# Keys and values of the second mixer in the gap between two loops, four gather slots, a reordered edge softmax

### What is the reference?

```python
# graph attention, layer 1
h = h_dir * h_mag
scores = h[src] @ a_s + h[tgt] @ a_t
mx = jnp.maximum(segment_max(scores, tgt, N), -1e9)
ex = jnp.exp(scores - mx[tgt])
agg = segment_sum(h[src] * (ex / (segment_sum(ex, tgt, N)[tgt] + 1e-10))[:, None], tgt, N)
# mixer, layer 1: 4 heads of 32
qkv = x @ W_qkv
k = softmax(k, axis=nodes)
context = einsum('bhld,bhle->bhde', k, v)
out = einsum('bhde,bhld->bhle', context, q * scale) @ W_out + b_out
# then 8 experts on every node (top 2 of 8 have weight), x + sum of w_e * expert_e
```

### Which lines change?

Four things. The first loop computes only the three score columns; keys and values are computed in the gap from the stored normalized x2, pair by pair, with a running maximum and a rescaled sum. The gathers of h have four slots (two pairs) in place of two, and the gap gathers two pairs. The last loop sums both tiles of pair j+2 in the body of pair j, and it is unrolled by two; on VectorE the maxima of the second tile stand before x3. The subtraction reads the shift from PSUM and writes the weights in the order of the matmul, and the exponential works on that in place; the widening copy on ScalarE is gone. A block for a rare case (more edges than slots) is moved, and the exponent is clamped at 1000.

```diff
# first loop, TensorE (VectorE and ScalarE no longer wait for or copy keys and values)
-                def keys_values(p):
+                def scores(p):
                     wait(pe, b_x2T, p + 1)
-                    for k in range(KD):
-                        pe.matmul(ps[6][:, 0:TP], wqkv1[:, k, HID1:2 * HID1], x2T[:, k, :],
-                                  start=(k == 0), stop=(k == KD - 1))
-                    for u in range(2):
-                        for k in range(KD):
-                            pe.matmul(ps[6][0:T, TP + u * HID1:TP + u * HID1 + HID1],
...
# gap, TensorE
+                def keys_values(p):
+                    pe.wait_ge(m_load[p % X_SLOTS], 16 * (p // X_SLOTS + 1))
+                    wait(pe, m_e, p - 1)
+                    wait(pe, m_v, p - 1)
+                    x = x_slots[p % X_SLOTS]
+                    for k in range(KD):
+                        pe.matmul(kv_bank(p)[:, 0:TP], wqkv1[:, k, HID1:2 * HID1], x[:, k, :],
+                                  start=(k == 0), stop=(k == KD - 1))
+                    for u in range(2):
+                        for k in range(KD):
+                            last = pe.matmul(kv_bank(p)[0:T, 256 + u * HID1:256 + (u + 1) * HID1],
+                                             x[:, k, u * T:u * T + T], wqkv1[:, k, 2 * HID1:3 * HID1],
+                                             start=(k == 0), stop=(k == KD - 1))
+                    last.then_inc(m_kv, 1)
...
+                for s in range(PAIRS + 2):
+                    if s < PAIRS:
+                        keys_values(s)
+                    if 0 <= s - 1 < PAIRS:
+                        turn(s - 1)
+                    if s >= 2:
+                        add(s - 2)
# gap, VectorE: k_run = max(k_run, max of this pair's keys); ctx_sum = ctx_sum * exp(old - new) + part
# gap, GpSimd
-                gather_h(pool, 0)
-                for u in range(2):
-                    wait_apart(pool, c_rows[u], 16 * CH)
+                gather_h(pool, 0, 0, 0)
+                gather_h(pool, 1, 1, 0)
# gathers
-                wait(pool, c_agg, t - 1)
-                wait(pool, c_rows[u], 16 * CH * i)
+                slot = 2 * odd + u
+                wait(pool, c_agg, t - 3)
+                wait(pool, c_rows[slot], 16 * CH * half)
# last loop, TensorE body
-                    if front:
-                        weighted_sums(j + 1, 1)
...
                         if e == 3 and ahead:
-                            weighted_sums(j + 2, 0)
+                            weighted_sums(j + 2, 0, odd)
+                            turn_max(j + 2, 1)
...
                         if e == 4 and ahead:
-                            turn_max(j + 2, 1)
-                        if e == 5 and ahead:
                             shift_row(j + 2, 1)
+                        if e == EX - 1 and ahead:
+                            weighted_sums(j + 2, 1, odd)
# last loop, ScalarE
-                def widen(i, u):
-                    t = 2 * i + u
-                    wait(act, c_row, t + 1)
-                    wait(act, c_P, t)
-                    act.copy(edge_base, col(ps[3][:, P:P + T], CH)).then_inc(c_wide, 1)
-
                 def edge_exp(i, u):
                     t = 2 * i + u
                     wait(act, c_P, t + 1)
-                    wait(act, c_agg, t - 1)
-                    act.activation(edge_p[:, u, :, :], edge[:, u, :, :].rearrange("p d c -> p c d"), ACT.Exp,
+                    act.activation(edge_p[:, u, :, :], edge_p[:, u, :, :], ACT.Exp,
                                    bias=bits[:, 0:1], scale=LN2).then_inc(c_E, 1)
...
                     if ahead:
-                        widen(j + 2, 1)
+                        edge_exp(j + 2, 1)
                     if front:
                         router_exp(j + 1)
                         hand_on(j + 1)
-                    if ahead:
-                        edge_exp(j + 2, 1)
# last loop, VectorE
-                    wait(dve, c_wide, t + 1)
-                    dve.tensor_tensor(edge[:, u, :, :], edge[:, u, :, :], edge_base, ALU.subtract).then_inc(c_P, 1)
+                    wait(dve, c_row, t + 1)
+                    wait(dve, c_agg, t - 1)
+                    dve.tensor_tensor(edge_p[:, u, :, :], edge[:, u, :, :].rearrange("p d c -> p c d"),
+                                      mid(ps[3][:, P:P + T], CH), ALU.subtract).then_inc(c_P, 1)
...
                     add_expert(j, 2)
+                    if ahead:
+                        one_hot(j + 2, 1)
+                        maxima(j + 2, 1, odd, half)
                     if front:
                         x3(j + 1)
                     add_expert(j, 3)
                     if ahead:
-                        one_hot(j + 2, 1)
-                        maxima(j + 2, 1)
+                        shift(j + 2, 1)
                     add_expert(j, 4)
-                    if ahead:
-                        shift(j + 2, 1)
                     if front:
                         router(j + 1)
+                    if ahead:
+                        edge_weights(j + 2, 1)
                     add_expert(j, 5)
                     if front:
                         shares(j + 1)
                     add_expert(j, 6)
-                    if ahead:
-                        edge_weights(j + 2, 1)
                     add_expert(j, 7)
```

More of the change, by code:

```diff
@@ L56 @@
 EDGE_BITS = 14
+EXPONENT_CAP = 1000.0
 ROW16 = D + 1
@@ L220, in gps_kernel @@
         bnt = kT_all[:, 3700:3700 + 64].rearrange("p (l v n) -> p l v n", l=2, v=2)
[L221 to L225, removed]
+        dst_all = v_all[0:T, :][:, 0:850].bitcast(I32)
+        dstf = v_all[0:T, :][:, 900:985]
+        cnt = v_all[0:T, :][:, 1000:1050]
+        startf = v_all[0:T, :][0:1, 1100:1150]
+        starti = v_all[0:T, :][0:1, 1200:1250].bitcast(I32)
         dstw = kT_all[:, 4450:4450 + NT * CH].bitcast(I32)
@@ L1291, in _ @@
                 pipeline(pe, body)
-                for stage in (turn_x2, keys_values, raw_h):
+                for stage in (turn_x2, scores, raw_h):
                     stage(LAST)
@@ new lines, in gps_kernel @@
+        ctx_sum = wo_flat[:, 2300:2300 + HID1 + 1]
+        ctxs = wo_flat[:, 2440:2440 + P]
+        ctxT = wo_flat[:, 2570:2570 + P]
+        g1 = wo_flat[:, 2700:2700 + D]
+        k_max, k_run, k_neg, k_old = (wo_flat[:, n:n + 3] for n in (3000, 3003, 3006, 3009))
+        k_inv = wo_flat[:, 3012:3013]
+        x_slots = [h1, h2, uT, uTf, hnT, x2T]
+        c_x = again(b_x)
+        c_xT = again(b_xT)
+        c_base = again(b_base)
+        c_idx = again(b_idx)
+        c_rows = [sem("c_rows_gathered_0"), sem("c_rows_gathered_1"), sem("c_rows_gathered_2"),
+                  sem("c_rows_gathered_3")]
@@ new lines, in gps_kernel @@
+        c_hot = again(b_hot)
+        c_xb = again(b_xb)
+        c_hk = again(b_seg)
+        c_V = again(b_cnt)
+        c_vm = again(b_router)
+        c_vT = again(b_mag)
+        c_chain = again(b_hn)
+        c_dg = again(b_hnTp)
+        c_row = again(b_hnT)
+        c_E = again(b_lin)
+        c_P = again(b_x1)
+        c_agg = again(b_xf)
+        c_se = again(b_norm)
+        c_hc = again(b_nb)
+        c_ss = again(b_u)
+        c_ball = again(b_uTp)
+        c_th = again(b_uT)
+        c_lin = again(b_lg)
@@ new lines, in gps_kernel @@
+        c_x3 = again(b_zs)
+        c_norm = again(b_w)
+        c_nb = again(b_wE)
+        c_u = again(b_wTp)
+        c_uTp = again(b_wT)
+        c_uT = again(b_bo)
+        c_lg = again(b_A)
+        c_zs = again(b_h1)
+        c_e = again(b_B)
+        c_top = again(b_h2)
+        c_w = again(b_Y)
+        c_w2 = again(b_acc)
+        c_wTp = again(b_x2s)
+        c_wT = again(b_normp)
+        c_b2 = again(b_nbp)
+        c_A = again(b_up)
+        c_g = again(b_x2Tp)
+        c_Y = again(b_x2T)
@@ new lines, in gps_kernel @@
+        c_acc = again(b_x2Ts)
+        c_out = again(b_hr)
+        c_in = again(b_s1)
+        c_wE = again(b_in)
+        again(b_hv)
+        rows16 = [ring16[:, 0, :, 0:2 * ROW1], ring16[:, 1, :, 0:2 * ROW1]] \
+            + [t[:, 0:CH * ROW1].bitcast(F16).rearrange("p (c d) -> p c d", c=CH) for t in (kT_all, v_all)]
+        low_all = v_all[0:T, 6200:6200 + NT]
+        edge_iota = kT_all[:, 4650:4650 + CH * T // 2].bitcast(F16).rearrange("p (d c) -> p d c", c=CH)
+        edge_p = wo_flat[:, 0:CH * T].bitcast(F16).rearrange("p (u c d) -> p u c d", u=2, c=CH)
@@ new lines, in gps_kernel @@
+        edge = hot_flat[:, :].rearrange("p (u d c) -> p u d c", u=2, c=CH)
+        BALL_NORM = ROOT_STEPS + 2
+        BALL_STEPS = ROOT_STEPS + 10
+        TOP_STEPS = 18
+        m_load = [sem(f"m_x_loaded_{n}") for n in range(X_SLOTS)]
+        m_kv = sem("m_keys_values")
+        m_max = sem("m_running_max_steps")
+        m_e = sem("m_k_exp")
+        m_old = sem("m_rescale_exp")
+        m_v = sem("m_v_copied")
+        m_t = sem("m_k_turned")
+        m_c = sem("m_k_turned_copied")
```

(198 more changed lines are left out.)

230 lines of the change are left out of this document (24 added, 206 removed).

### What did one profiled run look like?

The page is one execution under the profiler, slowest core; times in us unless marked ns, Lnnn a source line. Parts: engine busy times, 40 slices in busy tenths (PEclk is TensorE's granted clock), DMA queues, the critical chain, the costliest instruction groups (busy, mean ns, idle before and its releaser), DMA issues. The chain is left out here.

```text
span 3553.7 us, 50456 instructions
## 1 busy us (share of the span) xinstructions
PE 3010.9 (85%) x14540; PEld 2495.7 (70%) x14540; DVE 2138.2 (60%) x6109; ACT 1368.1 (38%) x2271; POOL 1976.9 (56%) x2088
## 2 busy tenths in 40 slices
PE   3898799999999999999998637777878777777788
PEld 2554588888888888888887636666767676767676
DVE  4767656566565656666553345666666666666664
ACT  2553133333333333333333134454544444444442
POOL 1233656666565656656530356666666666767650
PEclk7999899999999999999999568899999898999999
DMA  4345433333333333333320323333333333333330
GB/s 140 95 117 176 129 100 113 114 108 110 106 113 105 114 106 112 116 105 109 108 68 30 118 80 100 99 100 99 100 102 98 98 101 95 105 92 107 96 91 9
DMA packets 227546, 362.75 MB, mean 102 GB/s; under 512 B 48621, under 2 KB 169505, under 8 KB 227486
## 3 DMA queue, kind: packets, MB, share of 16 engines
q0 software_dynamic: 86400, 236.97, 24.0%
q1 hardware_dynamic: 138576, 122.51, 11.7%
q10 hardware_dynamic: 2510, 2.56, 0.2%
HBM read 304.20 MB, written 57.70 MB: 102 GB/s over the span
## 5 line engine op out<-in xcount | busy, mean ns | idle before, releaser
L415 POOL DMA_INDIRECT ring<-xtab,idx x900 | 941.7, 1046 | 270.2 <-issue 269.6
L1700 POOL DMA_INDIRECT ring<-htab,idx x900 | 897.6, 997 | 267.2 <-issue 266.9
L1361 ACT ACTIVATE h<-ps,bn 128x250 f32<-128x250 f32 x800 | 400.8, 555 | 906.4 <-PE ps L1157 721.6
L2097 PE MATMUL ps<-W,h 128*125 128x256 f32 x1600 | 406.9, 403 | 1.0 <-ACT h L2188 1.0
L2078 PE MATMUL ps<-uT,W 128*128 128x250 f32 x1600 | 373.9, 379 | 29.3 <-ACT uT L2175 29.3
L1157 PE MATMUL ps<-h,W 128*128 128x250 f32 x1600 | 372.6, 375 | 18.6 <-ACT h L1361 18.6
L1285 PE MATMUL ps<-Wo,h 128*125 128x256 f32 x1600 | 380.2, 380 | 3.7 <-ACT h L1361 1.2
L1157 PE MATMUL ps<-uT,W 128*128 128x250 f32 x1600 | 379.5, 380 | 1.8 <-ACT h L1361 1.8
L2078 PEld LDWEIGHTS ps<-uT,W 128*128 128x128 f32 x1600 | 304.9, 193 | 74.5 <-issue 36.9
L2097 PEld LDWEIGHTS ps<-W,h 128*125 128x125 f32 x1600 | 315.3, 204 | 48.7 <-ACT h L2188 1.4
L1157 PEld LDWEIGHTS ps<-h,W 128*128 128x128 f32 x1600 | 301.6, 190 | 58.6 <-issue 25.2
(11 more groups left out here) (350 smaller groups left out, 4469.9 us busy)
## 6 DMA issues: line engine op xcount, KB each, us to landing
ring<-xtab,idx POOLq DMA_INDIRECT x900
ring<-htab,idx POOLq DMA_INDIRECT x900, 2.8
htab<-hrow SPq DMA_DIRECT2D x25, 252.0 KB
htab<-h SPq DMA_DIRECT2D x25, 252.0 KB
xtab<-Wo SPq DMA_DIRECT2D x25, 250.0 KB
nslow_d<-zeros SPq DMA_DIRECT2D x25, 250.0 KB
base<-nslow_d SPq DMA_DIRECT2D x25, 250.0 KB
xin<-in_x SPq DMA_DIRECT2D x25, 250.0 KB
```

The costliest lines, as they stand in the source:

```text
L415: pool.indirect_dma_start(ring16[:, u, c, 0:2 * D], None, xtab, bass.IndirectOffsetOnAxis(ap=idx[:, u, c:c + 1], axis=0)).then_inc(b_rows[ ...
L1361: act.activation(target[:, m, :], ps[bank][:, m * D:m * D + TP], ACT.Relu, bias=bn[:, layer, 1, 2 * e + m:2 * e + m + 1], scale=bn[:, laye ...
L1700: pool.indirect_dma_start(ring16[:, u, c, 0:2 * ROW1], None, htab16, bass.IndirectOffsetOnAxis(ap=idx[:, u, c:c + 1], axis=0)).then_inc(c_ ...
L2097: last = pe.matmul(ps[4 + e % 2][0:T, u * D:u * D + D], src[:, k, u * T:u * T + T], W2[:, e, k, :], start=(k == 0), stop=(k == KD - 1))
```

### How fast was the old version?

| what | us |
|---|---|
| time, median of 3 | 3558.07 |
| profiled execution, its own time | 3555.55 |
| its span | 3553.7 |
| TensorE / VectorE / ScalarE / GpSimd busy | 3010.9 / 2138.2 / 1368.1 / 1976.9 |
| gap: start of the first gap instruction to the end of the context sums | 1968.4 to 2030.6 |
| last loop, one pair (bias matmul of one pair to that of the next) | 2722.57 to 2780.61 |
| last loop, VectorE, one tile: one-hot, score column, product, maximum (mean) | 1.32, 0.24, 1.33, 2.50 |
| last loop, VectorE, one tile: subtraction (mean) | 1.32 |
| last loop, ScalarE, one tile: widening copy, exponential (mean) | 2.03, 4.32 |
| last loop, waits of 15 to 16 pairs: wT, xn, rows of h | 96.1, 80.9, 8.5 |

### What was expected?

TensorE was taken to bound the first loop (busy 393 of 400 us), the chain from biases to x3 to lengthen last-loop pairs. 3558 - 43 + 20 - 8 + 70 is about 3597 us; forecast 3590, range 3525 to 3640.

### What happened to the run time?

Change in run time: +0.5%.

After the change the kernel takes 3575.47 us (median of 5 runs, 3575.16 to 3576.1), 0.5% more than before: the ratio is 1.005, with a 95% interval of 1.0039 to 1.0061. The profiled execution has a span of 3573.7 us, 20.0 us more than before.

A forecast was written before the change was run, and what follows sets the result against it.

The forecast's parts named there:

- Keys and values out of the first loop: First layer's expert loop: 1.71 us of TensorE work leaves each of 25 pairs, about 43 us less.
- The context sums in the gap: Gap: 25 steps of about 2.7 us at full clock, plus first load, about 80 us against 62, 20 us more.
- The gather of pair 1 in the gap: Start of the last loop: this gather no longer delays the first pair, about 8 us less.
- The last loop: Last loop, 58 us a pair: about 3 us more a pair, 70 us in 23 pairs.
- The maxima: Last loop, VectorE: second tile's maxima, 5.4 us, come before x3 on the chain from biases to x3.
- The stretch from x3 to the end of the biases: Last loop: TensorE's 6.45 us wait for wT goes, 4 us of weighted sums enter; some 3 us a pair won.
- The subtraction and the exponential: Last loop: strided read moves to the subtraction, 3.0 us more; exponential falls from 4.3 to about 2 us, 2.3 less.
- The way to the faster side: Subtraction 2.5 us and full TensorE clock in the gap: last loop only about 20 us more, near 3545 us; faster 0.27.

### Why was the prediction right in its sign, and how its errors cancelled?

The forecast was 3590 us, slower (its own terms add up to 3597 us); 3575.5 us was measured, against 3558.1 us before. The main cause of the measured outcome: the change shortens the first loop by 42.5 us, and two places where work was put take more than that back. With the second tile's maxima behind x3 again (x3 is the next pair's features ahead of their last normalization; TensorE's turning of the maxima was moved along), the kernel takes 3457.4 us in place of 3575.5; with the gather of pair 1 taken out of the gap alone, 3544.0 us; with both, 3425.9 us, 131 us less than the kernel before. So the ideas of the change pay; the two placements cost 149.6 us.

- **Keys and values out of the first loop: forecast 43 us less, measured 42.5 us less.** TensorE was busy 98% of that loop at the full granted clock, and a pair became shorter by what left it (61.68 to 59.94 us, where 1.71 us of matmuls left).

- **The context sums in the gap: forecast 20 us more, measured 6.3 us more.** The step count and the clock were right: 25 steps, with a granted clock of 0.92 over the stretch, where before it was 0.50. But each step was sized at 2.7 us and took 2.39 us, and the 12 us left for slow first steps and the first load were too many: the load took 3.3 us from its issue to the first matmul.

- **The gather of pair 1 in the gap: forecast 8 us less, since it no longer delays the first pair; what it costs in the gap was put at nothing, and that step failed.** The gain came: VectorE's waits for the rows of pair 1 (10.2 and 8.9 us in the kernel before) are gone, and the first step of the last loop, from the bias matmul of pair 0 to that of pair 1, fell from 66.9 to 60.1 us, 6.8 us less. It stays at 60.1 us with the gather moved behind the gap, so it comes with the four slots: with two, GpSimd had stood idle for 47.8 us until the sums of pair 0 freed one. The price was 28.7 us at the end of the gap. GpSimd issues one gather in 1.25 us (0.95 busy, 0.30 between), so its list with 72 of them, from 1931 to 2025.6 us, lasts longer than the mixer, which was done at 2001.2 us. The gap is a block, and no engine leaves it before the last is done: VectorE stood still for 30.6 us. With 36 gathers in the gap, as before, it stood still for 0.3 us and the kernel took 3544.0 us.

- **The last loop: forecast 3 us more a pair and 70 us in all, measured 1.7 us a pair (59.74 against 58.09) and 25.7 us from the first pair to the last.** The mechanism was right. The biases of a pair (a matmul of the experts' biases with the router's weights) release VectorE's work on the next pair's x3, x3 releases the turned features, these the router and its weights, and these the next biases; whatever VectorE does inside this ring lengthens the pair. The maxima (5.3 us) were put into it, and taking them out again brought the pair to 54.8 us. The stretch from x3 to the end of the biases was forecast to gain 3 us and did: 2.1 us up to the biases, 0.9 us at the biases themselves. One term was mis-sized. The subtraction and the exponential were forecast as 0.7 us longer together, and from the start of the one to VectorE's next step they are 0.6 us shorter (7.16 to 6.53): the pass with the strided read takes about as long on VectorE (4.20 us) as it did on ScalarE (4.32), as forecast, but the 1.28 us of a table load (ScalarE's change to the exponential's table) now pass while ScalarE waits for the subtraction. So 22 pairs took 36 us more, and the first step (6.8 us less, above) and the last (43.6 to 39.7 us, which the forecast left out) took 10.7 us of that back.

- **The way to the faster side needed the full clock in the gap, which nearly came (0.92), and a subtraction of 2.5 us, which did not come (4.20 us) and did not help in the form that was tried.** With the subtraction contiguous (2.49 us) and the strided read back on ScalarE (4.3 us) the kernel took 3691.3 us. The Trainium skill, page "SBUF — State Buffer", section "Door 1: The DMA port swizzle", says that SBUF has 16-byte lines and that each access to a new line pays a penalty. The traces agree as far as they go: the read steps over 18 float16 values, 36 bytes, and takes 4.3 against 2.17 us on ScalarE, and 4.20 against 2.49 us on VectorE, where the order of the second operand, in PSUM, changed as well. They do not show the lines themselves. They also show that not all of the longer subtraction is the stride: contiguous it took 2.49 us with the shift read from PSUM, 1.32 us before with the shift widened in SBUF.

So the forecast came near the time partly by luck, because errors cancelled: the 28.7 us at the gap's end, which stand in no term, against the 14 us by which the sums in the gap, and the 34 us by which the steady pairs of the last loop, were sized too high.

### What carries over to other kernels?

Work that is put "into a gap" is free only up to the engine that leaves the gap last: add up each engine's own list there, the one that issues gathers included. In a software-pipelined loop, find the ring that runs from one pair to the next, and put work for later pairs only where the engine of the ring would wait anyway; moving 5.3 us of work a pair from before x3 to behind it took 118 us off the kernel. A strided read does not vanish when it changes engines, so ask which of the two passes has a wait or a table load that it can hide.

### What was not expected of the hardware?

The time between GpSimd's last gather of the gap and the next instruction of the other engines was 6.2 us (2025.57 to 2031.75 us); with VectorE as the last engine it was 0.3 us. GpSimd's DRAIN, the instruction with which each engine ends a block, fills it, up to 2031.5 us. With the gather of pair 1 moved out the DRAIN also ends 7.1 us after the last gather (1977.8 to 1984.9 us), but there other engines work on until 1999 us and nothing waits for it. What GpSimd does in this time the traces do not show: from 2027.1 to 2031.6 us no engine is busy and no DMA moves.

Whether a table load on ScalarE hides behind a wait differs from kernel to kernel. With one wait before the exponential the load ran at once and the exponential waited after it (2740.43 and 2743.05 us). With a second wait before it, in the run with the strided read back on ScalarE, ScalarE stood idle for 0.97 us and the load began only when the subtraction was done, so its 1.28 us came on top. The kernel before has two waits as well, but its load does not tell the two apart: ScalarE's own work ended 0.1 us after the subtraction (2740.16 us). That the number of waits is what decides was not tried by itself.
